# Keys and half the values of the last attention, computed in the first routed layer and read back from DRAM

### What is the reference?

```python
x = x + _L0_xattn_ref(_layernorm(x), ctx_1024, ctx_1024, ...)   # 16 heads of 64, bias
x = x + _L0_ffn_ref(_layernorm(x), ...)                         # routed: 8 experts, top 2
x = x + _L1_xattn_ref(...); x = x + _L1_ffn_ref(...)
x = x + _L2_xattn_ref(...); x = x + _L2_ffn_ref(...)            # masked attention; routed, top 1
x = x + _L3_xattn_ref(_layernorm(x), ctx_1024, ...)             # 16 heads of 64, no bias
x = x + _L3_ffn_ref(_layernorm(x), ...)                         # shared expert + routed, top 2

def _L3_xattn_ref(x, context, Wq, Wk, Wv, Wo):
    q = (x @ Wq).reshape(B, N, HEADS, DIM_HEAD)
    k = (context @ Wk).reshape(B, M, HEADS, DIM_HEAD)
    v = (context @ Wv).reshape(B, M, HEADS, DIM_HEAD)
    sim = jnp.einsum('bihd,bjhd->bhij', q, k) * SCALE
    attn = jax.nn.softmax(sim, axis=-1)
    return jnp.einsum('bhij,bjhd->bihd', attn, v).reshape(B, N, INNER) @ Wo
```

### What was edited?

A new class `ContextAhead` computes, during the first routed layer, the keys of the last attention for all 8 groups and both batches (32 units of 128 x 512) and the values of the first 4 of 8 key tiles of each batch (16 units). A unit is six fp32r products of 512 columns into one of three PSUM banks, a copy by ScalarE, and a 256 KB store to DRAM that ScalarE's queue issues. Units 0 to 6 run in `route`, 7 to 26 in `routed_experts` ahead of the transposes, 27 to 47 behind the last expert. The high and low parts of the context, made in the first attention as before, are kept for this. The last attention (`given`) loads keys and half the values from DRAM in each phase, and has a fill table of its own; it no longer splits the context. In all the attentions with split keys, ScalarE's cast of new keys moves behind the evacuation of the transposes of its slot, and `QUAD`, the table of the third attention, has three fills in other places.

```diff
+        if given:
+            self.projections = [("Q", 0), ("V", 1)]
...
-        ((4, 1), ("O1",)), ((4, 2), ("R0",)), ((5, 1), ("V", 0)), ((7, 1), ("V", 1))]
+        ((4, 1), ("O1",)), ((5, 1), ("V", 0)), ((6, 1), ("V", 1)), ((6, 2), ("R0",))]
+GIVEN = [((0, 1), ("O0",)), ((0, 2), ("R1",)), ((1, 1), ("Q", 0)), ((2, 1), ("O1",)), ((2, 2), ("R0",)),
+         ((3, 1), ("V", 1))]
...
+        AHEAD, STAGES = 48, 4
+        k_ahead = [nc.dram_tensor(f"k_ahead{b}", (8, P, SK), F32, kind="Internal").ap() for b in range(B)]
+        v_ahead = [nc.dram_tensor(f"v_ahead{b}", (8, P, 4 * P), F32, kind="Internal").ap() for b in range(B)]
+        ahead_stored = [sem(f"ahead_stored{i}") for i in range(STAGES)]
...
+                        if kv:
+                            kv.load_values(sp)
+
+                    if kv:
+                        @block.gpsimd
+                        def _(pool):
+                            kv.low_parts(pool, 0)
...
+                        if kv:
+                            kv.high_parts(act, 0)
...
+                if att.given:
+                    k_loaded = shared("att_k_loaded")
+                    v_loaded = shared("att_v_loaded")
+                    k_raw = sb(nm + "_k_raw", [P, SK], F32, own)
+                    V = sb(nm + "_V", [P, B, SKT, cols], F32, own)
...
+                def load_k(sp, g, b):
+
+                    sp.dma_start(k_raw[:], k_ahead[b][g]).then_inc(k_loaded, 16)
+
+                def load_v(sp, g, b):
+
+                    sp.dma_start(V[:, b, 0:4, :], v_ahead[b][g].rearrange("p (t c) -> p t c", t=4)
+                                 ).then_inc(v_loaded, 16)
...
-                    cs = [sb(nm + "_ctx" + part, [P, KT, B * SK], F32R, own) for part in ("_high", "_low")]
-                    ws = [sb(nm + "_w" + part, [P, KT, 2 * cols], F32R, own) for part in ("_high", "_low")]
+                    cs = ctx_parts
+                    ws = [sb(nm + "_w" + part, [P, KT, cols if att.given else 2 * cols], F32R, own)
+                          for part in ("_high", "_low")]
...
+                            if att.given and kind != "last":
+                                g = 0 if kind == "first" else ph[1] + 1
+                                sp.wait_ge(qk_split, count(ph, 3, 3))
+                                load_k(sp, g, 1 - b)
+                                if kind != "first":
+                                    sp.wait_ge(pv_ready, count(ph, 2, 0))
+                                load_v(sp, g, 1 - b)
...
+                        if att.given and hf == 0:
+                            pe.wait_ge(v_loaded, count(ph, 16, 16))
...
-                            act.wait_ge(fill_taken, n)
-                            nc.scalar.copy(K[:, b, 0, cut], k_raw[:, cut]).then_inc(k_high, 1)
...
+                    def k_cast(f, n, b):
+
+                        cut = slice(f[2] * N, (f[2] + 1) * N)
+                        if att.given:
+                            act.wait_ge(k_loaded, n)
+                        else:
+                            act.wait_ge(fill_taken, n)
+                        nc.scalar.copy(K[:, b, 0, cut], k_raw[:, cut]).then_inc(k_high, 1)
...
+                        def casts_at(i, slot):
+                            if att.given and i == 1 and kind != "last":
+                                k_cast(("K", 0, slot), count(ph, 16, 32), 1 - b)
+                            for k, (when, f) in enumerate(fl):
+                                if when == (i, slot) and f[0] == "K":
+                                    k_cast(f, fills_before(att, ph, k + 1), 1 - b)
...
                             evacuate(ph, 2 * i)
+                            casts_at(i, 0)
                             if more and att.mask:
                                 exps(ph, (2 * i + 3) % steps, 2 * i + 3)
                             takes_at(i, 1)
                             evacuate(ph, 2 * i + 1)
+                            casts_at(i, 1)
                             takes_at(i, 2)
...
+                    if att.given:
+                        high_parts(xs, xnT, 0, T)
+                        for n in range(SK // N):
+                            k_cast(("K", 0, n), 16, 0)
+                    elif att.parted:
                         high_parts(xs, xnT, 0, T)
                         act.wait_ge(ctx_loaded[0], 16)
                         high_parts(cs, ctxT, 0, SK)
                     for n, f in enumerate(att.projections):
                         if f[0] == "K":
                             take(f, n + 1, 0)
-                    if att.parted:
+                            if att.packed:
+                                k_cast(f, n + 1, 0)
+                    if att.parted and not att.given:
                         act.wait_ge(ctx_loaded[1], 16)
                         high_parts(cs, ctxT, SK, 2 * SK)
...
+                            kv.take(act, 0, 1)
                         act.wait_ge(shifted, 2)
                         nc.scalar.activation(ex[:], lg[:], ACT.Exp).then_inc(exps_ready, 1)
                         nc.scalar.activation(second[:], diff[:], ACT.Exp).then_inc(exps_ready, 1)
+                        if kv:
+                            kv.take(act, 1, 7)
...
+                            kv.project(pe, 0, 2)
                         pe.wait_ge(hot_ready, 1)
                         hots = both[:].rearrange("p j e -> p (j e)")
                         nc.tensor.matmul(bank[1][:, 0:TT * E], below[:], hots, start=True, stop=True)
                         nc.tensor.matmul(bank[2][:, 0:TT * E], ones[:], hots, start=True, stop=True).then_inc(counted, 1)
+                        if kv:
+                            kv.project(pe, 2, 7)
...
+                if kv:
+                    gathered_y = sortedT[:].rearrange("p k t -> p (k t)")[:, 0:choices * TT * D].rearrange(
+                        "p (c j d) -> p c j d", c=choices, j=TT)
...
+                        for i in range(STAGES):
+                            sp.wait_ge(ahead_stored[i], 16 * (AHEAD // STAGES))
...
+                        kv.low_parts(pool, 1)
...
+                        kv.project(pe, 7, 27)
                     for n in range(NT // 4):
                         if n % 2 == 0:
...
+                        kv.project(pe, 27, AHEAD)
...
+                        kv.take(act, 7, 27)
+                        kv.high_parts(act, 1)
...
+                        kv.take(act, 27, AHEAD)
...
+        class ContextAhead:
+            def __init__(self, own):
+                self.own = own
+                self.ctx = [sb("ctx_" + part, [P, KT, B * SK], F32R, own) for part in ("high", "low")]
+                self.raw = sb("ahead_raw", [P, KT, 8 * P], F32, own)
+                self.loaded = sem("ahead_loaded")
+                self.high, self.split = sem("ahead_w_high"), sem("ahead_w_split")
+                self.ready, self.taken = sem("ahead_ready"), sem("ahead_taken")
+            def begin(self):
+                own = self.own
+                self.w = [[sb(f"ahead_{kind}_{part}", [P, KT, 8 * P], F32R, own) for part in ("high", "low")]
+                          for kind in ("k", "v")]
+                self.stage = sb("ahead_stage", [P, STAGES, N], F32, own)
+                self.units = [("K", g, b, n) for g in range(8) for b in range(B) for n in range(SK // N)] \
+                    + [("V", hf, b, t) for b in range(B) for t in range(4) for hf in range(2)]
+            def load_values(self, sp):
+                sp.wait_ge(self.split, 2)
+                self.load(sp, 1)
+            def load(self, sp, m):
+                cut = slice((m + 1) * P, (m + 2) * P)
+                for kt in range(KT):
+                    sp.dma_start(self.raw[:, kt, :].rearrange("p (g c) -> p g c", c=P),
+                                 a["L3_wqkv"][0:8, :, kt, cut].rearrange("g p c -> p g c")).then_inc(self.loaded, 16)
+            def high_parts(self, act, m):
+                act.wait_ge(self.loaded, 16 * KT * (m + 1))
+                for i in range(2):
+                    cut = slice(i * N, (i + 1) * N)
+                    nc.scalar.copy(self.w[m][0][:, :, cut], self.raw[:, :, cut]).then_inc(self.high, 1)
+            def low_parts(self, pool, m):
+                for i in range(2):
+                    cut = slice(i * N, (i + 1) * N)
+                    pool.wait_ge(self.high, 2 * m + i + 1)
+                    nc.gpsimd.tensor_tensor(self.w[m][1][:, :, cut], self.raw[:, :, cut], self.w[m][0][:, :, cut],
+                                            ALU.subtract).then_inc(self.split, 1)
+            def project(self, pe, lo, hi):
+                for u in range(lo, hi):
+                    kind, gh, b, nt = self.units[u]
+                    if kind == "K":
+                        pe.wait_ge(self.split, 1 if gh < 4 else 2)
+                    else:
+                        pe.wait_ge(self.split, 4)
+                    if u >= 3:
+                        pe.wait_ge(self.taken, u - 2)
```

(84 more changed lines are left out.)

1 line of the change is left out of this document (removed).

### What does the profiler show before the change?

The page is one execution under the profiler, slowest core; times in us unless marked ns, Lnnn a source line. Parts: engine busy times, 40 slices in busy tenths (PEclk is TensorE's granted clock), DMA queues, the critical chain, the costliest instruction groups (busy, mean ns, idle before and its releaser), DMA issues. The chain is left out here.

```text
span 2591.9 us, 41281 instructions
## 1 busy us (share of the span) xinstructions
PE 2109.5 (81%) x14554; PEld 1607.9 (62%) x14555; DVE 1282.6 (49%) x2377; ACT 970.0 (37%) x1744; POOL 317.7 (12%) x356
## 2 busy tenths in 40 slices
PE   4999999973984875798888644799999996788964
PEld 3777777752872554565656433577777774588964
DVE  4656665652223455576767632466666664431111
ACT  3555555531321123555655401455555553110100
POOL 1111111102001000100100011111111111300002
PEclk9999999995997988899999957799999998799987
DMA  4000000003224000000000023000000001312231
GB/s 161 8 9 9 9 9 9 9 10 124 69 75 144 1 3 28 1 8 11 1 11 3 1 67 97 6 8 8 8 8 8 8 8 52 135 39 87 78 130 61
DMA packets 58930, 98.67 MB, mean 38 GB/s; under 512 B 9386, under 2 KB 48306, under 8 KB 55346
## 3 DMA queue, kind: packets, MB, share of 16 engines
q1 hardware_dynamic: 55000, 86.96, 10.1%
q0 software_dynamic: 3840, 10.49, 1.2%
HBM read 77.90 MB, written 19.53 MB: 38 GB/s over the span
## 5 line engine op out<-in xcount | busy, mean ns | idle before, releaser
L620 PE MATMUL psum<-ident,L_prob 128*128 128x128 f32 x3136 | 420.8, 278 | 35.4 <-ACT L_probT L804 34.7
L620 PEld LDWEIGHTS psum<-ident,L_prob 128*128 128x128 f32 x3136 | 359.1, 142 | 122.2 <-issue 52.0
L754 ACT ACTIVATE L_prob<-psum,L_negmax 128x1024 f32<-128x1024 f32 x256 | 285.5, 1115 | 328.6 <-DVE L_negmax L866 328.6
L1016 DVE COPY L_probT<-psum 128x512 f32<-128x512 f32 x392 | 270.8, 691 | 225.3 <-PE psum L620 224.7
L866 DVE TENSOR_REDUCE L_negmax<-psum 128x1 f32<-128x1024 f32 x256 | 301.6, 1220 | 132.4 <-PE psum L581 132.4
L596 PE MATMUL psum<-L_probT,L_V 128*64 128x256 f32 (+2 forms) x3200 | 350.8, 391 | 11.1 <-ACT L_probT L804 10.6
L581 PE MATMUL psum<-L_K,L_Q 64*128 64x512 f32 (+1 forms) x2048 | 294.6, 416 | 25.7 <-issue 11.6
L804 ACT COPY L_probT<-psum 128x512 f32<-128x512 f32 x392 | 225.9, 576 | 169.9 <-PE psum L620 169.9
L596 PEld LDWEIGHTS psum<-L_probT,L_V 128*64 128x64 f32 (+2 forms) x3200 | 188.9, 131 | 152.7 <-issue 67.0
L581 PEld LDWEIGHTS psum<-L_K,L_Q 64*128 64x128 f32 (+1 forms) x2048 | 180.7, 187 | 88.2 <-issue 43.4
L754 ACT ACTIVATE L_prob<-L_prob,L_negmax 128x1024 f32<-128x1024 f32 x128 | 147.1, 1149 | 176.1 <-DVE L_negmax L886 165.6
(11 more groups left out here) (317 smaller groups left out, 2676.5 us busy)
## 6 DMA issues: line engine op xcount, KB each, us to landing
L3f_up_sb<-in_L3f_up SPq DMA_DIRECT2D x8, 1888.0 KB
L0f_up_sb<-in_L0f_up SPq DMA_DIRECT2D x8, 1024.0 KB
L3f_down_sb<-in_L3f_down SPq DMA_DIRECT2D x8, 944.0 KB
L_wqkv<-in_L_wqkv SPq DMA_DIRECT2D x20, 256.0 KB, 3.3
L_mraw<-in_L_mask SPq DMA_DIRECT2D x2, 2048.0 KB, 10.9
by_slot<-zeros SPq DMA_DIRECT2D x1, 3072.0 KB, 17.2
result_by_slot<-zeros SPq DMA_DIRECT2D x1, 3072.0 KB, 24.9
L0f_sorted_x<-by_slot SPq DMA_DIRECT2D x3, 1024.0 KB, 8.4
```

The source lines that it names most:

```text
L620: last = nc.tensor.transpose(TR[i][:, j * P:(j + 1) * P], prob[:, s % att.probs, kt * P:(kt + 1) * P], ident[:])
L754: nc.scalar.activation(prob[:, s % att.probs, :], src, ACT.Exp, bias=negmax[:, s:s + 1], accum_out=sums[:, s:s + 1]).then_inc(prob_ready, 1)
L1016: nc.vector.tensor_copy(probT[:, hf, h, 4:8, q * P:(q + 1) * P], TR[1][:, :].rearrange("p (k q) -> p k q", q=P)).then_inc(evac_dve, 1)
```

### How long did it take before?

| what | value |
|---|---|
| time, median of 3 (lowest to highest) | 2601.53 us (2594.5 to 2607.37) |
| time of the profiled execution, its span | 2593.68 us, 2591.9 us |
| busy: TensorE, VectorE, ScalarE, GpSimd | 81%, 49%, 37%, 12% of the span |
| granted TensorE clock, mean | 0.91 |
| TensorE idle behind the first routed layer's gate, 600 to 620 us | 20 of 20 us |
| TensorE in the last attention, 1680 to 2150 us | 468.74 of 470 us busy |

### What was predicted before the run?

It took the last attention to be bound by TensorE, busy 468.74 of 470 us, and summed 2601.5 - 61 - 10 + 12 - 4 = 2538 us. Range: 2515 to 2566 us, 8 times in 10.

### Faster or slower?

Faster: a run takes 2.5% less time than it did.

The changed kernel takes 2538.09 us (median of 4 runs, 2525.4 to 2544.8) against 2604.45 us before on the same chip (4 runs, 2594.5 to 2609.89): a ratio of 0.975, 95% interval 0.9717 to 0.9784. The two profiled executions span 2591.9 and 2523.6 us, 68.3 us apart.

The account below looks back on a forecast made before the run.

Parts of the forecast that it names:

- The length of a phase: Last attention: a phase takes about 28.5 us, 4.1 less, as pairs without projection fills start 7.13 us apart.
- a chain through scores, maxima, exponentials, an evacuation and the transposes: First attention's last phase, which projects nothing more: this chain is the limit, with pairs 7.13 us apart.
- The count and the start: Last attention: 15 of 16 phases project, so 61 us go; fills and context split at its start save 10 us.
- The cost in the first routed layer: First routed layer: 48 units, a delayed gate chain and stores beside scatter and gather lose 12 us.
- the forecast 1.4: First routed layer: six products at 0.24 us spacing make 1.4 us a unit; 21 units need 31 us.
- the strongest counter-case: Units stay at half clock, 2.8 us each, and last attention keeps 35 us of gain: about 2625 us; slower 0.04.
- the delay of the gate's chain: First routed layer: the gate chain is delayed by 2 us, part of the 12 us lost.
- the moved casts and fills: Casts of new keys and fills in other places: worth perhaps 4 us.

### Why was the prediction right, and where it wasn't?

**The main cause of the measured 2.5%.** The last attention was bound by TensorE, and the change took the key projections and half the value projections from it. Its phases fell from some 32.5 to 28.5 us and the stage from 564.6 to 493.4 us: 71.2 us, more than the 68.3 us between the two profiled executions. With products of the same number and size put back on TensorE, and nothing else of the old work, the phases went back to 31.9 us, the stage to 542.4 and the whole to 2587.7 us (one run). So some 3.4 of the 4.0 us of a phase are TensorE's time and not that of ScalarE, whose copies stayed away; the other 0.6 us stays open.

**The length of a phase: right.** It was forecast at 28.5 us, from the only phase of the first attention that projects nothing for a successor, where pairs lie 7.13 us apart. Measured: 28.50 to 28.53 us. The forecast gave as the limit a chain through scores, maxima, exponentials, an evacuation and the transposes. The trace bears it out in part: in the loop TensorE waits 14.7 us, all of it for evacuations of the transposes, but it is still busy 384.02 of 399.20 us. The phase is close to both limits.

**The count and the start: two errors that cancelled.** All 15 phases that project for a successor were to gain, 61 us together, and the start of the stage, up to its first maximum, 10 us. The phase ahead of the loop gained 0.2 us: it multiplies no values in its first half, so TensorE already waited there, and it now ran at a granted clock of 0.82 and not 0.94. 14 phases gained 56 us, and the start gained 14.7 (12 us in three other kernels with the same code). That the sum of the two came out at 71 us is luck.

**The cost in the first routed layer: right in kind, a little small.** A loss of 12 us was forecast for making the keys and values there; 15.9 were measured, and 12.4 to 18.6 in three other kernels with the same layer. All but the first of the 48 units, which began at half clock and took 2.7 us, ran at 1.36 to 1.6 us each, near the forecast 1.4 (at which 21 units are 29 to 30 us and not the 31 that it gave), with the clock at 0.92 and 0.97 of its full level in the two long stretches, so the strongest counter-case (half clock throughout) did not come. The term that was mis-sized is the delay of the gate's chain: 2 us forecast, 6.8 measured. Of these, 2.2 us are an operation of VectorE that takes 2.35 us and not 0.17 for as long as GpSimd makes the low parts of the weights beside it, and 2.15 us are the exponential, whose table ScalarE now loads behind the copy of the first unit, as it takes its work in order. The other 2.4 us are the gate's own products at a lower clock, which a kernel without the change shows too.

**A term that was left out, and one far too small.** Left out was the start of the program. The load of the key weights was issued in a block whose end waits for SyncE; behind 6 MB of zeros its issue took 11.0 us, and the first attention began 10.6 us later. With that load issued inside the attention, its start was back and the whole took 2527.7 us. Too small were the moved casts and fills, forecast at 4 us, where the third attention became 22.6 us shorter. Casts and table alone, in the kernel before, shortened that stage by 6.2 us. The other 16 or so were two stops of TensorE at the turns of that stage's loop, by all signs loads of its instructions, which went because the new code of the first routed layer moved the loop. In the kernel with casts and table alone, moving the code by waits that do nothing took the stops away without any key or value computed ahead: the stage fell from 461.2 to 441.6 us.

So one large term was understood, and two unforeseen ones, +10.6 and -16, nearly cancelled: that 2538 us was met to a tenth is luck. With the load placed rightly the forecast sum would have been too high by about 10 us.

**The loop's stops.** The Trainium skill (Runtime: NRT & Kernel Launch, Instruction fetch mechanics) says that each engine's instructions come in blocks of 16 KiB, fetched in sequence ahead of need, and that a taken branch to a target outside the current window of two such blocks stalls the engine until the target has been fetched. The traces agree on the blocks (31 packets for 0.51 MB) and on the stall at a taken branch: the stops are at the turns of a loop, and where they are missing 19 packets fewer are loaded. They don't agree on the window: in five of the seven kernels this loop, for which its first turn brings 6 packets, made its other turns without a packet and without a stop. Why it is held at one place of the code and not at another no run here shows.

### What carries over to other kernels?

Before pricing work that is taken off a bound engine, look for a stretch of the same loop that already lacks it: its length is the price of what remains, and here 28.5 us were forecast from it and 28.5 measured. A transfer that nobody needs soon should not be issued in a block whose end everyone waits for, least of all behind large transfers: here that cost the start 10.6 us. And where a stage that a change doesn't touch gains or loses, look for waits that name no releaser at a loop's turn and for packets on the instruction queue, and move the code by harmless instructions before crediting the change.

### What did the runs show of the hardware that was not expected?

- A loop of TensorE can stand still at its turn for a load of its instructions: twice in the third attention, pairs of 13.7 to 14.3 us where 5.8 to 7.5 us are usual, with 31 instead of 12 instruction packets. Whether it does hangs on where the code stands, and it is all or nothing: either no turn but the first brings a packet, or every turn brings 7 to 9. The turns of the first and the last attention's loops show no such pair in any of these traces.
- SyncE needs 11.0 us for the two issues of the key weights behind 6 MB of zeros. They take 3.07 us nine microseconds later in the program, and the two issues of the value weights, of the same size, take 1.02 us in the routed layer, with little ahead of it. The time of an issue went with what was still ahead of it in the queues.
- Filled with products of 512 columns, TensorE stayed near its upper level of 2.4 GHz (0.92 and 0.97 granted) in stretches that had been granted 0.59 and 0.51 in the kernel before, where it idled for most of them.
- A small operation of VectorE took 2.35 us and not 0.17 while GpSimd subtracted 128 x 1024 elements beside it, in four kernels of four; the two ended together.
